# A two-layer block with a selective scan: five token blocks for four, and element work moved to VectorE and PSUM

**Profiler page.** The page is one execution under the profiler, slowest core; times in us unless marked ns, Lnnn a source line. Parts: engine busy times, 40 slices in busy tenths (PEclk is TensorE's granted clock), DMA queues, the critical chain, the costliest instruction groups (busy, mean ns, idle before and its releaser), DMA issues. The chain is left out here.

```text
span 843.1 us, 12430 instructions
## 1 busy us (share of the span) xinstructions
PE 735.8 (87%) x3684; PEld 632.2 (75%) x3684; DVE 591.2 (70%) x790; ACT 507.1 (60%) x1230; POOL 608.3 (72%) x494
## 2 busy tenths in 40 slices
PE   5999979999987999999999999998998767646556
PEld 2888758888876898888888888887877645535445
DVE  3301247114797688888886878899858888999993
ACT  2302037257846887877578768577687576854540
POOL 0001013078879999989899999999999889998751
PEclk9999969999997999999999999999999978857767
DMA  5334522543621241725432344334312520100000
GB/s 206 118 120 152 197 82 71 193 158 111 211 83 32 88 150 40 260 79 169 144 129 73 113 137 148 130 100 163 117 59 72 172 83 26 50 0 1 2 0 25
DMA packets 34866, 89.87 MB, mean 107 GB/s; under 512 B 3489, under 2 KB 8929, under 8 KB 34801
## 3 DMA queue, kind: packets, MB, share of 16 engines
q1 hardware_dynamic: 28640, 76.93, 27.1%
q10 hardware_dynamic: 6160, 12.16, 4.1%
HBM read 86.91 MB, written 2.16 MB: 106 GB/s over the span
## 5 line engine op out<-in xcount | busy, mean ns | idle before, releaser
L907 DVE TENSOR_TENSOR_SCAN hs<-dA,bu 128x512 f32<-128x512 f32 x256 | 301.3, 1210 | 52.0 <-POOL bu L1225 20.5
L1225 POOL TENSOR_TENSOR bu<-du,Bb 128x1024 f32<-128x1024 f32 x128 | 302.2, 2363 | 23.1 <-DVE hs L907 22.4
L1114 ACT ACTIVATE dA<-dt,negA 128x255 f32<-128x255 f32 x512 | 220.1, 464 | 121.9 <-DVE hs L907 119.1
L558 PE MATMUL fr<-xn,ring 128*128 128x256 f32 x992 | 226.2, 386 | 2.3 <-issue 2.3
L561 PE MATMUL fr<-cst,hs 128*128 128x128 f32 x1024 | 159.3, 306 | 65.1 <-DVE hs L907 30.8
L558 PEld LDWEIGHTS fr<-xn,ring 128*128 128x128 f32 x992 | 190.2, 194 | 29.0 <-issue 3.0
L561 PEld LDWEIGHTS fr<-cst,hs 128*128 128x128 f32 x1024 | 134.4, 158 | 90.3 <-issue 39.6
L922 DVE SCALAR_TENSOR_TENSOR yacc<-fr,ct,yacc 128x512 f32<-128x512 f32 x240 | 167.9, 739 | 15.1 <-PE fr L561 14.3
L1142 POOL TENSOR_TENSOR h<-h,sig 128x256 f32<-128x256 f32 x40 | 29.3, 735 | 87.8 <-ACT sig L955 47.1
L558 PE MATMUL acc<-h,down_sb 128*128 128x256 f32 x320 | 74.5, 379 | 0.0
L558 PE MATMUL acc<-z,ring 128*128 128x256 f32 x256 | 61.4, 396 | 5.2 <-DVE x_sb L856 3.3
(11 more groups left out here) (125 smaller groups left out, 897.0 us busy)
## 6 DMA issues: line engine op xcount, KB each, us to landing
ring<-chunks SPq DMA_DIRECT2D x88, 512.0 KB, 3.3
down_sb<-down_w SPq DMA_DIRECT2D x40, 256.0 KB, 2.9
gate_sb<-gate_w SPq DMA_DIRECT2D x32, 256.0 KB, 3.0
Bb<-bcast ACTq DMA_DIRECT2D x16, 512.0 KB, 5.6
ring<-res SPq DMA_DIRECT2D x12, 512.0 KB, 4.3
ring<-res SPq DMA_DIRECT2D x12, 256.0 KB, 3.0
out_t<-xres ACTq DMA_DIRECT2D x4, 512.0 KB, 3.9
x_in<-x_t ACTq DMA_DIRECT2D x3, 512.0 KB, 4.2
```

What stands on the lines that cost most here:

```text
L558: return nc.tensor.matmul(out, w, x, start=start, stop=stop, skip_group_check=True)
L907: V.tensor_tensor_scan(hs[:, K % NHS, cols], dA[p % 2][:, :], bu[:, K % NBU, cols], 0.0, ALU.mult, ALU.add).then_inc(s_scan, 1)
L1114: m = A(dA[p % 2][:, d * tb + 1:(d + 1) * tb], dt[:, j, 1:tb], ACT.Exp, scale=negA[:, j, n:n + 1])
L1225: TT(b, du[:, jg * JG:(jg + 1) * JG, 0:tb], Bb[:, n:n + 1, 0:tb].to_broadcast([P, JG, tb]), ALU.mult).then_inc(s_bu, 1)
```

**Timings so far.**

| | before |
|---|---|
| time, median of 3 runs | 844.77 us (843.91 to 845.65) |
| profiled execution, its own time | 844.89 us |
| span in the trace | 843.1 us |
| TensorE (PE) busy | 735.8 us, 87% |
| TensorE weight loads (PEld) busy | 632.2 us, 75% |
| GpSimd (POOL) busy | 608.3 us, 72% |
| VectorE (DVE) busy | 591.2 us, 70% |
| ScalarE (ACT) busy | 507.1 us, 60% |
| read from HBM | 86.91 MB |

**Computes.**

```python
xn = layernorm(x)
# first layer: a Taylor-like branch, a SwiGLU of width 1248, a linear base with eight LoRA experts
approx_up = xn @ up_w.T
delta = xn @ gate_w.T - local_point
keep = abs(delta) <= 2.5
approx = approx_up @ local_approx_output.T
for m in 1..6:                      # powers of delta; the last two only where keep
    approx += (delta**m / m! * approx_up * (keep if m > 4 else 1)) @ fuse_weight[:, :, m - 1].T
x = x + approx + (silu(xn @ g.T) * (xn @ up.T)) @ down.T + base(xn) + experts(xn)

xn = layernorm(x)
# second layer: a selective scan over the tokens, and a linear layer with LoRA
xs, gate = split(xn @ W_in.T)                   # 1024 channels each
u = silu(causal_conv4(xs))
ts, B, C = rms(split(u @ W_x.T))                # 32, 16, 16
dt = softplus(ts @ W_dt.T + b_dt)
state = state * exp(dt * A) + (dt * u) * B      # per token, 1024 channels x 16 states
y = (sum(state * C) + u * D) * silu(gate)
x = x + y @ W_out.T + linear_lora(xn)
```

**Change tried.** The tokens are cut into five blocks of 128, 256, 256, 256 and 128, and all four order tables are new. The sums over taps of the convolution are on VectorE for the first three blocks and on GpSimd for the last two (before: VectorE for the first block, GpSimd for three). The six powers go to VectorE for all blocks and read `delta` from PSUM, with the local point added in the same instruction; the size `|delta|` is written over PSUM by ScalarE. The 1/std of both layer norms stays in PSUM, and the products with it are all on VectorE. For softplus the bias `b_dt` becomes one more row of the weights `wdt`, against a row of ones in `bct`; ScalarE takes `|x|` of two tiles in one instruction, and VectorE forms `max(x,0) + log` in one instruction from PSUM, in place of two `Relu` on ScalarE and a sum on GpSimd. Sums over the four feature tiles on VectorE are one reduction instead of two adds.

```diff
-SIZES = (256, 256, 256, 256)
+SIZES = (128, 256, 256, 256, 128)
+POOL_CONV = (False, False, False, True, True)
...
-CONV = tuple(max(c - 1, 0) for c in range(NB))
+CONV = tuple(sum(POOL_CONV[:c]) for c in range(NB))
...
@@ loads
-                    sp.dma_start(wdt[:, :, :], gate_w[:, :, H:H + P].rearrange("j p m -> p j m")).then_inc(s_wdt, 16)
+                    for lo, hi in ((0, ONE), (ONE + 1, P)):
+                        sp.dma_start(wdt[lo:hi, :, :],
+                                     gate_w[:, lo:hi, H:H + P].rearrange("j p m -> p j m")).then_inc(s_wdt, 16)
+                    b_dt = res[:, C_VEC + V_BDT:C_VEC + V_BDT + NJ]
+                    sp.dma_start(wdt[ONE:ONE + 1, :, :], b_dt.rearrange("p j -> j p").unsqueeze(0),
+                                 allow_slow_non_contiguous=True).then_inc(s_wdt, 16)
@@ when TensorE may write a PSUM buffer again
                 elif s in ("mean0", "mean1"):
-                    eng.wait_ge(s_rstd[int(s[-1])], 2 * c + 1)
+                    eng.wait_ge(s_xn[int(s[-1])], c + 1)
...
                 elif s == "updelta":
-                    eng.wait_ge(s_uds, 3 * c + 3)
+                    eng.wait_ge(s_pow, 7 * c + 7)
...
                 elif s == "wx":
-                    eng.wait_ge(s_rr, 2 * c + 1)
+                    eng.wait_ge(s_bct, c + 1)
...
                 elif s == "dx":
-                    eng.wait_ge(s_xb, NP * c + i + 1)
+                    eng.wait_ge(s_m, NP * c + i + 1)
@@ VectorE
-            def add_up(src, sq, tb, sem_, n):
-                V.tensor_tensor(sq[:, 0:2, 0:tb], src[:, 0:2, 0:tb], src[:, 2:4, 0:tb], ALU.add).then_inc(sem_, 1)
-                dve.wait_ge(sem_, n + 1)
-                V.tensor_tensor(sq[:, 0, 0:tb], sq[:, 0, 0:tb], sq[:, 1, 0:tb], ALU.add).then_inc(sem_, 1)
+            def add_up(src, sm, tb, sem_):
+                V.tensor_reduce(sm[:, 0:tb], src[:, :, 0:tb].rearrange("p k t -> p t k"), AX_X,
+                                ALU.add).then_inc(sem_, 2)
...
                 elif s == "power":
+                    size, delta = psum("updelta", 0, c)[:, 0:tb], psum("updelta", 0, c)[:, TB:TB + tb]
                     for g in range(G):
...
-                        V.tensor_tensor(q[:, g, 0:tb], q[:, g - 1, 0:tb] if g else up[:, 0:tb], delta[:, 0:tb],
-                                        ALU.mult).then_inc(s_pow, 1)
+                        V.scalar_tensor_tensor(q[:, g, 0:tb], delta, nlp[:, :], q[:, g - 1, 0:tb] if g else up[:, 0:tb],
+                                               ALU.add, ALU.mult).then_inc(s_pow, 1)
...
+                elif s == "dt_c":
+                    at = NP * c + i
+                    dve.wait_ge(s_ln, 2 * at + 1)
+                    V.scalar_tensor_tensor(xb[:, :, 0:tb], halves(psum("dx", i, c), TB)[:, :, 0:tb], 0.0,
+                                           gs[:, :, 0:tb], ALU.max, ALU.add).then_inc(s_m, 1)
@@ ScalarE, dt_a
-                    for d in range(2):
-                        x, b = psum("dx", i, c)[:, d * TB:d * TB + tb], vec(V_BDT + 2 * i + d)
-                        A(ee[:, d, 0:tb], x, ACT.Abs, bias=b).then_inc(s_e, 1)
-                        m = A(xb[:, d, 0:tb], x, ACT.Relu, bias=b)
-                    m.then_inc(s_xb, 1)
+                    A(ee[:, :, 0:tb], halves(psum("dx", i, c), TB)[:, :, 0:tb], ACT.Abs).then_inc(s_e, 1)
@@ GpSimd: steps that are gone
-                elif s in ("var0", "var1"):
...
-                    TT(xn, xn, rstd.unsqueeze(1).to_broadcast([P, KH, tb]), ALU.mult).then_inc(s_xn[l], 1)
-                elif s == "power":
...
-                    TT(xb[:, :, 0:tb], xb[:, :, 0:tb], gs[:, :, 0:tb], ALU.add).then_inc(s_m, 1)
```

More of the change, by code:

```diff
@@ L37 @@
 RX = 16
+ONE = 64
 LORA_SCALE = 2.0
@@ new lines @@
+    mean0++/0 winx:0+/1 winx:1+/2 winx:2+/1 var0++ winx:3+/2 g:0+/3 ffn1+ router++/0 updelta++/1 lora++/0
+    experts++ g:1+/2 wx+/3 base++ rms+ tay:0++ ct+/0 dx:0+/1 dx:1+/2 dx:2+/0 dx:3+/3 tay:1++ tay:2++ gu:0++/1
+    gu:1++/2
+    """,
+    """
+    tp:0/1 tay:3+ tp:1/2 loraout+ tp:2/0 tp:3/1 gu:2+/2 tp:4/0 tp:5/1 down:0+ down:1+ g:2/0 down:2+ tp:6/0
+    gu:3+/1 g:3/0 gu:4+/1 gu:5+/0 tp:7/1 tp:8/2 gu:6+/3 gu:7+/0 down:3+ down:4+ gu:8+/1 gu:9+/0 down:5+ down:6+
+    tp:9/1 tp:10/2 tp:11/3 tp:12/0 down:7+ tp:13/1 down:8+ tp:14/2 down:9+ tp:15/0 mean1+/1 yt:0/0 yt:1/2
@@ new lines @@
+    tp:16/3 tp:17/0 tp:18/2 mean0++/3 var1+ tp:19/0 var0++ tp:20/2 winx:0+/1 tp:21/0 router++/2 tp:22/0
+    winx:1+/1 tp:23/2 winx:2+/3 winx:3+/0 tp:24/1 ffn1+ updelta++/1 lora++/0 experts++ base++ tp:25/0 tp:26/1
+    wx+/2 tp:27/0 tp:28/1 g:0+/3 rms+ tp:29/0 tp:30/1 tay:0++ tp:31/0 ct+/1 dx:0+/2 yt:2/0 yt:3/1 dx:1+/3
+    tay:1++ g:1+/0 tay:2++ gu:0++/0 g:2+/1 gu:1++/0 gu:2++/1
+    """,
+    """
+    g:3/0 tp:0/1 tp:1/2 gu:3+/3 dx:2/0 tp:2/1 tp:3/2 tay:3+ tp:4/1 tp:5/2 down:0+ tp:6/1 tp:7/0 dx:3/2 down:1+
@@ new lines @@
+    gu:4+/0 tp:8/1 tp:9/3 down:2+ gu:5+/0 gu:6+/1 gu:7+/0 tp:10/2 tp:11/3 down:3+ tp:12/2 tp:13/3 down:4+
+    gu:8+/1 gu:9+/0 tp:14/2 tp:15/3 down:5+ tp:16/2 tp:17/3 down:6+ tp:18/1 tp:19/2 tp:20/3 down:7+ tp:21/0
+    tp:22/1 tp:23/2 down:8+ loraout+ down:9+ tp:24/0 tp:25/1 tp:26/2 tp:27/3 wout:0- wout:1- wout:2- wout:3-
+    tp:28/0 mean1+/1 mean0++/2 tp:29/3 tp:30/0 tp:31/3 var1+ yt:0/0 yt:1/3 var0++ tp:32/0 winx:0+/1 router++/0
+    tp:33/2 tp:34/3 tp:35/0 winx:1+/1 ffn1+ winx:2+/1 winx:3+/2 tp:36/0 tp:37/1 tp:38/3 base++ tp:39/0
@@ new lines @@
+    updelta++/1 tp:40/0 tp:41/2 wx+/3 tp:42/0 tp:43/2 rms+ lora++/1 experts++ tp:44/0 tp:45/2 tay:0++ ct+/0
+    dx:0+/1 tp:46/2 tp:47/0 dx:1+/3 tay:1++ tp:48/0 tp:49/2 tay:2++ tp:50/0 tp:51/1 tp:52/2 tay:3++ tp:53/0
+    g:0+/1 tp:54/0 tp:55/2 gu:0++/3 tp:56/0 tp:57/1 g:1+/2 dx:2+/0 tp:58/1 tp:59/2 gu:1++/3 tp:60/1 tp:61/2
+    down:0++ g:2+/1
+    """,
+    """
+    tp:62-/2 tp:63-/3 down:1+ yt:2-/0 yt:3-/2 dx:3/3 loraout+ tp:0/0 tp:1/2 tp:2/0 tp:3/2 g:3/1 tp:4/0 tp:5/2
+    gu:2+/3 gu:3+/0 tp:6/1 tp:7/2 tp:8/3 tp:9/0 gu:4+/1 gu:5+/0 tp:10/1 gu:6+/2 tp:11/1 tp:12/3 down:2+ tp:13/1
@@ new lines @@
+    tp:14/3 down:3+ tp:15/0 gu:7+/1 tp:16/0 tp:17/2 gu:8+/3 tp:18/0 tp:19/2 down:4+ tp:20/0 down:5+ tp:21/0
+    gu:9+/1 tp:22/0 tp:23/2 down:6+ down:7+ tp:24/0 tp:25/1 down:8+ down:9+ tp:26/0 tp:27/1 tp:28/2 tp:29/3
+    wout:0- mean1+/0 wout:1- wout:2- var1+ wout:3- mean0++/1 tp:30/2 tp:31/0 winx:0+/3 yt:0/0 yt:1/2 ffn1+
+    tp:32/0 tp:33/2 tp:34/3 tp:35/0 winx:1+/2 tp:36/0 var0++ tp:37/3 tp:38/0 tp:39/3 router++/1 updelta++/0
+    lora++/1 experts++ tp:40/2 tp:41/3 base++ winx:2+/0 tay:0++ tay:1++ tay:2++ tay:3++ winx:3+/0 tp:42/1
@@ new lines @@
+    tp:43/2 tp:44/3 loraout++ tp:45/1 tp:46/0 tp:47/2 tp:48/3 tp:49/1 g:0+/0 tp:50/1 tp:51/2 gu:0++/3 gu:1++/0
+    tp:52/1 tp:53/2 g:1+/3 wx+/0 tp:54/1 tp:55/2 g:2+/3 tp:56/1 tp:57/2 rms+ down:0++ down:1++ tp:58/1 ct+/0
+    tp:59/2 dx:0+/0 tp:60/1 tp:61/2 tp:62/1 tp:63/0 dx:1+/2 yt:2/0 yt:3/1 dx:2+/0 dx:3+/1
+    """,
+    """
+    tp:0/2 tp:1/3 tp:2/2 tp:3/3 gu:2+/0 tp:4/2 tp:5/3 gu:3+/0 tp:6/2 tp:7/3 gu:4+/0 down:2+ gu:5+/0 tp:8/2
+    tp:9/1 gu:6+/3 gu:7+/0 down:3+ down:4+ tp:10/1 tp:11/2 gu:8+/3 gu:9+/0 down:5+ tp:12/1 tp:13/2 down:6+ g:3/3
@@ new lines @@
+    tp:14/0 tp:15/1 down:7+ tp:16/2 tp:17/3 down:8+ down:9+ tp:18/0 tp:19/1 wout:0- tp:20/0 tp:21/1 mean1+/2
+    tp:22/3 wout:1- tp:23/0 var1+ wout:2- winx:0+/0 winx:1+/1 tp:24/2 winx:2+/0 tp:25/2 tp:26/3 wout:3-
+    winx:3+/1 tp:27/2 tp:28/3 ffn1+ tp:29/2 tp:30/3 tp:31/2 yt:0/2 yt:1/3 tp:32/2 tp:33/0 tp:34/3 tp:35/2 wout:0
+    tp:36/0 tp:37/2 tp:38/3 wout:1 tp:39/0 tp:40/1 tp:41/2 tp:42/3 tp:43/0 g:0+/1 tp:44/0 tp:45/1 g:1+/0 tp:46/1
+    tp:47/2 wx+/0 g:2+/1 rms+ tp:48/2 tp:49/3 tp:50/2 ct+/0 tp:51/3 dx:0+/0 tp:52/2 tp:53/3 dx:1+/0 tp:54/2
@@ L117 @@
+    tp:55/3 tp:56/2 tp:57/3 dx:2+/0 tp:58/2 tp:59/3 tp:60/2 tp:61/3 tp:62/2 tp:63/3
+    """,
+    """
+    yt:2-/2 dx:3/0 yt:3-/3 tp:0/2 tp:1/3 tp:2/2 wout:2- g:3/0 wout:3- tp:3/0 tp:4/1 tp:5/2 tp:6/3 tp:7/0 tp:8/1
+    tp:9/2 tp:10/0 tp:11/1 tp:12/2 tp:13/0 tp:14/1 tp:15/2 yt:0/0 yt:1/1 tp:16/2 tp:17/0 tp:18/3 tp:19/1 wout:0
+    wout:1 tp:20/0 tp:21/2 tp:22/1 tp:23/0 tp:24/2 tp:25/1 tp:26/0 tp:27/2 tp:28/1 tp:29/0 tp:30/2 tp:31/1
+    yt:2/0 yt:3/1 wout:2 wout:3
     """,
@@ new lines @@
+    sc:8 st:6 gu:3+ sc:9 g:3 sc:10 gu:4+ gu:5+ sc:11 st:7 sc:12 st:8 gu:6+ gu:7+ gu:8+ gu:9+ st:9 sc:13 st:10
+    sc:14 st:11 sc:15 st:12 sc:16 st:13 x1+ st:14 xsum1+ st:15 sc:17 fin:0 fin:1 sc:18 st:16 mean1+ st:17
+    mean0++ st:18 sqsum1+ sc:19 sc:20 var1+ st:19 sc:21 st:20 var0++ sc:22 st:21 sc:23 router++ st:22 conv:0+
+    st:23 sc:24 conv:1+ st:24 conv:2+ keepx+ conv:3+ power++ experts++ sc:25 sc:26 st:25 sc:27 st:26 sc:28 sc:29
+    st:27 sc:30 st:28 sc:31 g:0+ st:29 rms+ st:30 st:31 fin:2 fin:3 dt_c:0+ g:1+ dt_c:1+ gu:0++ g:2+ gu:1++
@@ new lines @@
+    st:4 st:5 sc:7 sc:8 gu:2+ sc:9 gu:3+ st:6 st:7 st:8 st:9 sc:10 sc:11 gu:4+ sc:12 sc:13 st:10 sc:14 sc:15
```

(86 more changed lines are left out.)

281 lines of the change are left out of this document (84 added, 197 removed).

**Effect.** Change in run time: +0.34%.

The kernel takes 847.84 us (843.46 to 849.84) against 844.39 us for the kernel before in the same comparison (842.75 to 846.65): a ratio of 1.0034, interval 1.0023 to 1.0046. It is slower by a third of a per cent. The profiled execution took 844.15 us, its span is 842.3 us; it is the second fastest of the kernel's 20, and where the 3.7 us between it and their median lie, no trace shows.

A forecast was written before the change was run, and what follows sets the result against it. TensorE was taken to bound the kernel through the middle and the scan at its end: 844.8 + 32 (narrow matmuls) - 49 (shorter last scan) - 2 (moved work) = 826 us, with 792 to 860 us in 8 cases of 10.

The forecast's parts named there:

- the moved work: Middle stages: work leaving GpSimd and ScalarE relieves them only about 2 us in all, as TensorE ends them.
- the price of narrow matmuls: TensorE: two 128-column blocks for one of 256 cost 649 x (2 x 127 - 205), about 32 us more.
- The last scan is half as long, which should take back about half of the 98 us, 49: Kernel's end: of TensorE's idle time from 600 us on, put at 98 us, the halved last scan returns about 49.
- The rival in which weight loads bound them at 160 ns: Narrow matmuls on TensorE: two blocks cost 75 us more, kernel 869 us; strongest way to a slower end (slower: 0.32).
- I count nothing for it: Head: gets shorter, but TensorE was already well filled and faster weight reading asks more of the DMA; 0 us counted.

**Why the prediction was wrong.**

The prediction was 826 us, faster; the kernel took 847.8 us, a ratio of 1.0034. A stage is here the time from the start of one block's scan to the start of the next.

The main cause: the two short blocks shorten the ends and add a stage, and the two come out even. The first scan starts after 120.9 us where it started after 187.3, and the last stage lasts 78.5 us where it lasted 140.7; that is 128.6 us saved. From the first scan to the last there are four stages of 642.9 us in all where there were three of 515.1; that is 127.8 us spent. A scan cannot start before most of its block's matmuls are done, and meanwhile the matmuls of the next block run beside the scan before. Two of the four stages now have halves that do not match: a scan of 128 tokens beside the matmuls of 256, and a scan of 256 beside the matmuls of 128. They are not half as long: 158.2 and 137.4 us, against 171.7 us for the mean of the stages before. Nor did the head halve with its tokens (120.9 us of 187.3): TensorE's idle time in it is 19.4 us where it was 18.0, and 28 us of the second block's matmuls run in it.

In the prediction's own terms: TensorE's busy time was to grow by 32 us and grew by 1.3 (735.8 to 737.1); its idle time was to shrink by 49 us, with 2 us more for the moved work, and shrank by 2.0 (107.2 to 105.2). The two errors stand against each other. With the price of narrow matmuls at what it measured, about 5 us, the same sum would have given 799 us, so that the forecast came as near as 22 us is luck.

- *The first of these is ended by TensorE.* With 80 records of the second block's gate and up matmuls left out, 14.5 us of busy time beside the first scan, that stage fell from 158.2 to 146.5 us and the kernel to 833.99 us. With most of the first scan's accumulations left out, 15.6 us less VectorE, it stayed at 159.4 us. This is shown. VectorE is busy 107 of 158 us in that stage: the short scan does not fill it.
- *The second is held by several engines at once.* VectorE is busy 128, GpSimd 122 and TensorE 111 of 137.4 us. Relieving VectorE, TensorE or GpSimd alone made it 135.0, 136.6 and 135.9 us; relieving VectorE and GpSimd together, 130.1 us. The first three are not clear of what two executions differ by. The stage is about as long as the last one of the kernel before, 140.7 us, in which a whole scan ran to the kernel's end with no further block's matmuls beside it. So the whole scan accounts for part of its length; what sets the remaining 130 us was not isolated. The chain that ended last goes through TensorE for 38% of the stage and through GpSimd's products for the scan for 28%; relieve TensorE and the products have 39%, relieve GpSimd and TensorE has 47%. Two chains of like length, each left over when the other is relieved, fit that, but no run relieved both. Single steps that wait for each other in the four fixed orders stay possible too. This is an argument, not a result.
- *"The last scan is half as long, which should take back about half of the 98 us, 49": this step failed, twice.* The idle time behind 600 us was 74.7 us, not the 98 us of the prediction, a slip in two subtractions; half of it would have been 37 us and the forecast 838. But the greater error is the step itself. Of TensorE's idle time the last stage did give back half (56.3 to 28.4 us), but the added stage ahead of it has 26.5 us of its own, with only half a block of matmuls left to run beside a whole scan (TensorE busy 111 of 137.4 us). The two last stages together leave TensorE as idle as the one last stage of before: 54.8 us against 56.3. Stage by stage, from the start on, the idle time was 18.0, 8.6, 2.5, 21.9 and 56.3 us, and is now 19.4, 10.9, 4.0, 16.1, 26.5 and 28.4: 107.2 us in all before, 105.2 after.
- *The price of narrow matmuls was mis-sized.* 32 us were predicted for two blocks of 128 in place of one of 256, from means over a full window. The chain that ended last in the kernel after, in which matmuls follow each other without a gap, gives the rates at a granted clock of 1.00 (start us, us, what; counts are of records; the first row has 256 columns, the second 128, the third is transposes of 128):

```profile
...
681.61 3.46 PE acc L591 x16
685.07 3.57 PE fr L591 x32
...
696.97 0.87 PE fr L594 x8
...
```

  16 records of 256 columns take 3.46 us, 216 ns each, and 32 of 128 columns 3.57 us, 112 ns each; the transposes, put at 127 ns in the prediction, take 109. The price is then 649 x (2 x 112 - 216) = 5 us. The rival in which weight loads bound them at 160 ns, with 869 us, falls: the price was almost in proportion to the columns.
- *For the head the prediction wrote "I count nothing for it".* The first scan came 66 us earlier. It did not show in the sum, since the extra stage stood against it. The heavier use of the DMA (105.5 MB read from HBM, before 86.9) did little: TensorE waited 5.3 us for one weight chunk and 2.7 us for other loads into its ring and buffers.
- *The moved work: its worth stays open.* The prediction gave it 2 us and left open that VectorE might end a stage. In the second stage of the kernel after VectorE is busy 155 of 167 us and TensorE 163; no run relieved either there, so whether the moved work lengthens it was not tested. The second and third stage take 347.3 us, two mean stages of before 343.4. With the products, powers and convolution sums moved alone, and four blocks, the kernel took 879.56 us; with five blocks and that work left on GpSimd, 939.36 us. Both have orders that were not fitted anew, so the worth of the moves by themselves stays open. What they show is that each half of the change alone is slow in an order made for something else.

**What to carry to other kernels.**

When the parts of a block overlap with those of the next, count the stages from hand-over to hand-over and give each the longer of its two sides: a short block at either end saves half a side there and leaves two stages whose sides do not match. With two sides of equal length that sum comes out even; work it out before counting the idle time at an end as won. It is still only a first estimate. Here it would have promised more than came: with the lengths of before, half a head, three stages of 171.7 us, a scan alone and half of one are 93.7 + 3 x 171.7 + 140.7 + 70.4 = 820 us, and the span was 842.3. Head and first stage took 279.1 us where the sum has 265.4, and the end 78.5 where it has 70.4: short blocks did not take half the time of whole ones. And where each engine has a fixed order, a step moved to another engine is a change of the order too: test both together.
